# Earlier maxima in the two attentions of a fused two-layer block: units in fewer slots, negation, transposes and copy two slots sooner

## The chip, the cores and the metric

One core of a Trainium2 chip. The metric is the device time of one execution in microseconds. The kernel before took 2887.47 us in the median of three runs (2877.99 to 2896.80). The execution that was profiled took 2890.35 us, of which its span (first to last instruction) is 2888.5 us.

## The reference, cut to what matters

Two layers run on 32 sequences of 256 tokens with 128 features. Each layer normalises the tokens, runs an attention, adds the result, normalises again and runs a mixture of eight experts. The first attention is causal with 16 heads of 8; the second is a differential attention over 32 half heads of 4. The scores of both go through a softmax:

```python
dots = jnp.einsum('bnih,bnjh->bnij', q, k)
dots = jnp.where(mask, jnp.float32(-100000.0), dots)
attn = jax.nn.softmax(dots, axis=-1)
...
scores = jnp.einsum('bhtd,bhsd->bhts', q, k)
attn_w = jax.nn.softmax(scores.astype(jnp.float32), axis=-1).astype(q.dtype)
```

The softmax needs, for every query and head, the maximum over the keys before the exponentials. The change concerns when those maxima are computed and passed on.

## The kernel before, in words

**Steps and stages.** An attention is a software pipeline over the 32 sequences. In step `i` the stages work on different sequences: s1 normalises and projects sequence i+2, s2 computes the maxima of sequence i+1, s3 computes scores, exponentials and values of sequence i, s4 ends the attention of i-1 (output projection and residual), s5 routes sequence i-2 to the experts. Every engine has its own program, and `steps` (L321) runs the same numbering on each: four steps written out, a loop whose body holds three steps (27 steps in nine rounds), and the rest written out. Semaphores that count events (`Event`, `wait`) join the engines; in the loop the value that is waited for is computed from the loop's index.

**Slots.** A step has ten slots. `chunk` (L338) deals the maximum units of s2 to the slots: 12 units in the first attention, 32 in the second. A unit is a product on TensorE into one of three banks AB (`max_unit`, L817) and one reduction over it on VectorE (`maxima`, L1334; L1348). In the first attention units take one or two products and a mask; in the second one product at L823. VectorE does its other small work between the units (`between`, L1260), by slot and by place k in the slot.

**From maxima to scores.** When all units of a step are reduced, VectorE negates the maxima into NM in two bfloat16 parts (L1252 and twice L1256, after slot 8). TensorE transposes them (L983, slot 9) into bank MI, ScalarE copies them out to MTS (L696, slot 9), and in the next step SyncE writes them to memory and reads them back into rows of QS (L441, L444). They are the extra rows of the score product, so TensorE waits for that transfer (`e_min`, L901) in the slot of the first group of scores, ahead of that slot's first unit.

**One bank for many things.** All small products of a step share bank MI: the transposes of the group outputs at the start of a step (L886, copied out at L716), the normalised input's transposes (L917), projections, router logits (L949), the attention output's transposes (L957, copied at L662), the rank products (L966), the output projection (L974) and the transposed maxima (L983). `bank_free` makes TensorE wait until the last reader of the bank is done; `free` names that reader at the start of a step.

**SyncE's queue.** In each step SyncE issues, in this order: the maxima's write and read (L441, L444), modulation rows (L451), the three parts of the split queries and keys (L470), the key loads (L478) and the six query loads (L483).

**The input's chain.** VectorE takes the statistics (L1228, L1233) early in a step; in the second attention they follow the combine of the experts' output (L1479 to L1488, in slot 0). GpSimd turns them into an inverse deviation (L1560 to L1569), ScalarE normalises (L730), TensorE transposes (L917, slot 1 or 2). At the end of a step VectorE scales the residual (L1317), masks keys (L1330) and places the routed rows (from L1430 or L1450), and GpSimd adds the residual (L1662) and scatters the rows (L1680).

Of the kernel before, what the change touches and what calls it, by code (L numbers as in the profile page):

```python
# [13 lines left out]
ALU, ACT, AX = mybir.AluOpType, mybir.ActivationFunctionType, mybir.AxisListType  # L14

P = 128
D = 128
T = 256
QB = T // P
# [3 lines left out]
NC8 = 8  # L23
# [7 lines left out]
HEADS = [2, 4]  # L31
# [62 lines left out]
def wait(eng, event, L, b, k=None, own=None):  # L94

    value = event.at(L, b, k)
    if not isinstance(value, int) or value > 0:  # L100
        eng.wait_ge(event.sem, value)
        if own is not None and not isinstance(value, int):
            eng.sem_inc(own, 1)


def build(nc, NB, ins, out):
    ctx = ExitStack()
    with ctx:
# [17 lines left out]
        IDB = sb("IDB", [P, P], BF16)  # L126
# [27 lines left out]
        NM = sb("NM", [P, QB, 64], BF16)  # L154
        MTS = sb("MTS", [P, T], BF16)
# [162 lines left out]
        loop_first, loop_steps = 2, (NB - 4) // 3 * 3  # L318
        attn_w = ["Wq", "Wk", "Wv", "Wo"]

        def steps(eng, step):  # L321

            for i in range(-2, loop_first):
                step(i, i % 3)
            with eng.Fori(loop_first, loop_first + loop_steps - 2, 3) as i:
                for r in range(3):
                    step(i + r, (loop_first + r) % 3)
            for i in range(loop_first + loop_steps, NB + 2):
                step(i, i % 3)

# [6 lines left out]

        def chunk(L, s):  # L338

            per = [[0, 2, 4, 6, 8, 9, 10, 11, 12, 12], [0, 4, 8, 12, 16, 20, 24, 27, 30, 32]][L]  # L340
            return range(per[s], per[s + 1]) if s < 9 else range(0)

        def group_of(L, s):
# [232 lines left out]
        def _(act):  # L576
# [29 lines left out]
            def layer(L):  # L606
# [24 lines left out]
                def chores(i, ph, s):  # L631
# [23 lines left out]
                    if s1 and s == 3 and L == 1:  # L655
                        wait(act, e_qkps, L, i + 2)
                        wait(act, e_split, L, i + 1)
                        nc.scalar.activation(QK[:, :], MI[:, :], ACT.Copy).then_inc(e_qk.sem, 1)
                    if s4 and s == 7:
                        wait(act, e_aoT, L, i - 1)  # L660
                        wait(act, e_y, L, i - 2)
                        nc.scalar.activation(AOT[:, :], MI[:, 0:T], ACT.Copy).then_inc(e_aot.sem, 1)  # L662
# [25 lines left out]
                    if s1 and s == 5 - L:  # L688

                        wait(act, e_split, L, i + 2, 2)  # L690
                        nc.scalar.activation(PARTS[:, 1, :], RES[:, :], ACT.Copy).then_inc(e_split.sem, 1)
                    if s2 and s == 9:
                        wait(act, e_nmT, L, i + 1)
                        wait(act, e_mout, L, i)
                        n = 2 * HEADS[L] * NC8
                        nc.scalar.activation(MTS[0:n, :], MIB[0:n, 0:T], ACT.Copy).then_inc(e_mts.sem, 1)  # L696

                def numerators(i, G, part):

# [78 lines left out]
        def _(pe):  # L778
# [35 lines left out]
            def layer(L):  # L814
# [53 lines left out]
                def step(i, ph):  # L868
                    s1, s2, s3, s4, s5 = stages(i)

                    free = [(e_mts, i, None) if not isinstance(i, int) or 0 <= i < NB else
                            (e_yg, i - 2, None) if i >= NB else (e_v, i + 1, None) if i > -2 else None]

                    def bank_free():
                        if free[0]:
                            wait(pe, free[0][0], L, free[0][1], free[0][2])

                    def uses(event, b, k=None):
                        free[0] = (event, b, k)
# [12 lines left out]
                    for s in range(SLOTS):  # L892
# [53 lines left out]
                        if s5 and s == 5:  # L946
                            bank_free()
                            for q in range(QB):
                                m = mm(MI[:, NEXP * q:NEXP * q + NEXP], H2T[:, P * q:P * q + P], RWT[:, 2 * L, :],  # L949
                                       start=True, stop=True)  # L950
                            m.then_inc(e_lgps.sem, 1)
                            uses(e_lg, i - 2)
                        if s4 and s == 7:
                            bank_free()
                            wait(pe, e_ao, L, i - 1)
                            for q in range(QB):
                                m = nc.tensor.transpose(MI[:, P * q:P * q + P], AO[:, q, :], IDF)  # L957
                            m.then_inc(e_aoT.sem, 1)
                            uses(e_aot, i - 1)
# [10 lines left out]
                        if s4 and s == 8:  # L970
# [4 lines left out]
                                       start=True, stop=True)  # L975
                            m.then_inc(e_y.sem, 1)
                            uses(e_yg, i - 1)
                        if s2 and s == 9:
                            bank_free()
                            wait(pe, e_nm, L, i + 1, own=w_pe)  # L980
                            n = 2 * J * NC8
                            for q in range(QB):
                                m = nc.tensor.transpose(MIB[0:n, P * q:P * q + P], NM[:, q, 0:n], IDB[:, :])  # L983
                            m.then_inc(e_nmT.sem, 1)
                            uses(e_mts, i + 1)
                        if G is not None:
                            scores(i, ph, G, 2)
                        for u in units[1:2]:
# [110 lines left out]
        def _(dve):  # L1099
# [117 lines left out]
            def layer(L):  # L1217
# [17 lines left out]
                def step(i, ph):  # L1235
# [4 lines left out]
                    for s in range(SLOTS):  # L1240
                        units = list(chunk(L, s)) if s2 else []
                        for k in range(4):
                            for u in units[k:k + 1]:
                                maxima(i + 1, u)
                            between(i, ph, s, k)
                        if s2 and s == 8:

                            b = i + 1
                            wait(dve, e_amax, L, b)
# [505 lines left out]
```

## Time and profile before

| | us |
|---|---|
| median of three runs | 2887.47 |
| the profiled execution | 2890.35 |
| its span | 2888.5 |
| TensorE busy (matmul) | 2077.4 (72%) |
| VectorE busy | 1711.2 (59%) |
| ScalarE busy | 1392.9 (48%) |
| GpSimd busy | 1285.8 (45%) |

The profiled execution lies 2.88 us above the median of the runs. Busy shares are averages over stages with different limits: set-up to about 90 us, the first attention to about 920 us, the first experts to about 1340 us, the second attention to about 2700 us, then the second experts. In the rows, PE is TensorE, DVE VectorE, ACT ScalarE, POOL GpSimd and SP SyncE; a number such as L983 is the line of the kernel.

### The profile page before, as it was taken

How to read it: one execution, taken by the hardware profiler on the slowest of the kernel's cores; microseconds unless marked ns; L12 is line 12 of the kernel's file. 1: busy time of each engine (PE TensorE's matmuls, PEld its weight loads, DVE VectorE, ACT ScalarE, POOL GpSimd, SP SyncE). 2: the span in 40 equal slices, each digit the busy share in tenths (PEclk: the TensorE clock that was granted, in tenths of full speed). 3: DMA queues.
4: the chain of work that ended last, by engine and by line, in shares of the span. 5: the costliest groups of instructions: out<-in, count | busy, mean ns of one | idle time of the engine just before them, and what ended most of it. 6: DMA issues, size and time to landing. Idle time of an engine off the chain costs nothing.

```text
span 2888.5 us, 62342 instructions
## 1 busy us (share of the span) xinstructions
PE 2077.4 (72%) x16314; PEld 1246.1 (43%) x16391; DVE 1711.2 (59%) x4608; ACT 1392.9 (48%) x2969; POOL 1285.8 (45%) x1712
## 2 busy tenths in 40 slices
PE   3677777776776388885788778888888878888430
PEld 2454454554454277774333334443334333334220
DVE  3566666666665311111777777787777777776223
ACT  1344444444444133332466666666666666667210
POOL 1144444454444311112255556665565556555335
PEclk6898888989988699997799999999999999899675
DMA  7222222222222211111111122211211121111244
GB/s 223 56 61 66 73 58 71 72 59 71 72 58 60 54 53 54 54 54 53 49 49 49 43 59 56 57 45 47 59 55 49 45 56 54 42 45 35 71 123 96
DMA packets 181387, 180.78 MB, mean 63 GB/s; under 512 B 31570, under 2 KB 151522, under 8 KB 181104
## 3 DMA queue, kind: packets, MB, share of 16 engines
q1 hardware_dynamic: 168816, 153.18, 19.2%
q0 software_dynamic: 12288, 24.42, 3.2%
q8 instruction: 105, 1.72, 0.3%
q14 instruction: 178, 1.46, 0.2%
HBM read 115.85 MB, written 62.42 MB: 62 GB/s over the span
## 4 chain that ended last, share of the span: by engine, by line
PE 39%; issue 18%; DVE 13%; POOL 9%; DMA 7%; ACT 6%; SPq 2%; DVEq 2%; POOLq 1%; ACTq 1%; another core or an unknown queue 0%
PE OB L862 8%; PE CS L845 6%; PE AB L823 5%; PE CS L1035 4%; PE AB L1023 4%; DVE MX L1348 2%; POOL xs L1680 2%; PE MI L923 2%; POOL RSTD L1562 2%; DMA GY<-ys,GI 2%; ACT PT L709 1%; DMA parts_dram<-PARTS 1%; POOL QK L1633 1%; DVE KM L1330 1%; POOL RES L1636 1%
## 5 line engine op out<-in xcount | busy, mean ns | idle before, releaser
L1348 DVE TENSOR_REDUCE MX<-AB 128x2 f32<-128x512 f32 (+1 forms) x1408 | 945.4, 685 | 432.3 <-PE AB L823 274.3
L709 ACT ACTIVATE PT<-CS 128x512 f32<-128x512 f32 x1408 | 783.7, 600 | 303.1 <-PE CS L845 256.9
L845 PE MATMUL CS<-QS,KM 128*128 128x256 bf16 (+1 forms) x3072 | 561.1, 276 | 7.4 <-issue 3.7
L823 PE MATMUL AB<-KM,QS 96*128 96x512 bf16 x1024 | 413.2, 417 | 59.6 <-DMA QS<-max_dram 27.0
L862 PE MATMUL OB<-PT,VB 128*32 128x256 f32 (+1 forms) x6144 | 447.5, 383 | 6.3
L845 PEld LDWEIGHTS CS<-QS,KM 128*128 128x128 bf16 x3072 | 279.1, 103 | 232.4 <-ACT PT L709 71.7
L862 PEld LDWEIGHTS OB<-PT,VB 128*32 128x32 f32 x6144 | 140.1, 110 | 195.7 <-issue 137.6
L1504 DVE TENSOR_TENSOR OT<-CS,KM 128x256 f32<-128x256 f32 x71 | 30.1, 425 | 290.4 <-PE CS L1035 290.4
L1662 POOL TENSOR_TENSOR X<-X,YG 128x256 f32 (+1 forms) x64 | 54.0, 843 | 316.5 <-DVE YG L1317 316.5
L752 ACT ACTIVATE KM<-AB,BFC 128x256 f32<-128x256 f32 x214 | 89.5, 471 | 218.0 <-PE AB L1023 217.4
L823 PEld LDWEIGHTS AB<-KM,QS 96*128 96x128 bf16 x1024 | 104.6, 102 | 197.7 <-DVE MX L1348 107.6
L1643 POOL TENSOR_TENSOR RMS<-RMS,NHALF 128x32 f32<-128x32 f32 x32 | 174.4, 5449 | 5.4 <-POOL RMS L1641 4.9
L1712 POOL COPY KM<-WFC 128x512 f32 x71 | 43.6, 613 | 297.9 <-PE AB L1023 151.1
L1694 POOL DMA_INDIRECT GY<-ys,GIS x128 | 147.5, 1152 | 61.1 <-issue 32.9
L716 ACT ACTIVATE TOK<-MI 128x144 f32<-128x144 f32 x192 | 56.0, 292 | 242.9 <-PE MI L886 242.5
L1330 DVE TENSOR_SCALAR KM<-KU,CON 128x2048 bf16<-128x2048 bf16 x192 | 144.8, 770 | 41.3 <-DMA KU<-parts_dram 38.8
L886 PE MATMUL MI<-CON,OT 128*128 128x128 f32 x768 | 145.3, 320 | 28.0 <-issue 25.3
L1680 POOL DMA_INDIRECT xs<-H,SIDX x128 | 130.9, 1023 | 69.1 <-DVE SIDX L1441 34.9
L1023 PE MATMUL AB<-KM 128*128 128x256 f32 x428 | 111.9, 398 | 59.4 <-DVE KM L1513 59.4
L827 PE MATMUL AB<-KM,QS 96*128 96x256 bf16 x256 | 75.8, 397 | 107.3 <-DMA QS<-parts_dram 66.1
L1560 POOL TENSOR_SCALAR RSTD<-MV 128x2 f32<-128x2 f32 x128 | 29.2, 228 | 255.5 <-DVE MV L1233 250.5
L886 PEld LDWEIGHTS MI<-CON,OT 128*128 128x128 f32 x768 | 104.2, 163 | 82.6 <-issue 47.3
(258 smaller groups left out, 3722.5 us busy)
## 6 DMA issues: line engine op xcount, KB each, us to landing
parts_dram<-PARTS SPq DMA_DIRECT2D x192, 128.0 KB, 2.0
QS<-parts_dram SPq DMA_DIRECT2D x384, 64.0 KB
MB<-mod_dram SPq DMA_DIRECT2D x64, 320.0 KB, 3.3
KU<-parts_dram SPq DMA_DIRECT2D x64, 192.0 KB
KM<-xs SPq DMA_DIRECT2D x71, 128.0 KB, 2.0
ys<-OT SPq DMA_DIRECT2D x71, 128.0 KB, 1.7
KU<-parts_dram SPq DMA_DIRECT2D x64, 128.0 KB
X<-in_L_attn_x SPq DMA_DIRECT2D x8, 512.0 KB, 7.2
```

Source lines behind the costliest of these rows:

```text
L709: nc.scalar.activation(PT[:, (2 * G + kb) % 4, g0 * w:g1 * w], CS[n % 3][:, :], ACT.Exp).then_inc(e_exp.sem, 1)
L823: mm(bank[:, :].rearrange("p (j t) -> p j t", j=2), QS[0:ROWS, o, c, q * P:q * P + P], KM[0:ROWS, o, j:j + 2, c, :], start=True, stop=True ...
L845: x = mm(CS[n % 3][:, g * w:g * w + w], KM[:, o, j, c, kb * P:kb * P + P], QS[:, o, c, T - w:T], start=(g == 0), stop=bool(L), skip_group_ ...
L862: m = mm(OB[32 * g:32 * g + 32, (G % 2) * T + T - w:(G % 2) * T + T], VB[:, o, kb, head, :], PT[:, (2 * G + kb) % 4, g * w:g * w + w], sta ...
L886: m = nc.tensor.transpose(MI[:, P * x:P * x + P], OT[:, 2 * r + x // 2, P * (x % 2):P * (x % 2) + P], IDF)
L1023: m = mm(HB[(2 * r + k // 2) % 4][:, FT * (k % 2):FT * (k % 2 + 1)], WST[r % 2][:, P * k:P * k + P], XTT[r % 2], start=True, stop=True)
L1035: m = mm(YB[r % 2][:, D * a:D * a + D], HTT[r % 2][:, FT * k + P * a:FT * k + P * a + P], WPR[k // 2][:, bass.ds((e + k % 2 * NEXP) * D, D ...
L1330: v.tensor_scalar(KM[:, o, j, :, :], KU[:, :, :], CON[:, C_HM + 2 * L + j:C_HM + 2 * L + j + 1], None, ALU.mult).then_inc(e_km.sem, 1)
L1348: v.tensor_reduce(dst, src, AX.X, ALU.max).then_inc(e_amax.sem, 1)
L1643: g.tensor_tensor(RMS[:, :], RMS[:, :], NHALF[:, :], ALU.pow).then_inc(e_rms.sem, 1)
L1680: g.indirect_dma_start(dst[:, :], bass.IndirectOffsetOnAxis(SIDX[:, q, k:k + 1], 0), GX[:, q, :] if L else H2[:, q, :], None, bounds_check ...
L1694: g.indirect_dma_start(GY[:, q, k, :], None, ys0[:, :], bass.IndirectOffsetOnAxis(GIS[:, q, k:k + 1], 0), bounds_check=TILES0 * FT - 1, oo ...
```

## The change

Four edits. The maximum units go to the first six slots (first attention) or seven slots (second) of a step, by two or five per slot at first; on VectorE a slot's fourth and fifth unit are reduced one after the other at place 3. The negation follows slot 5 in the first attention and slot 6 in the second. The transposes and the copy stand in slot 7, ahead of those of the attention output in the same bank. At the start of a step the last reader of bank MI is now the scaled residual (`e_yg`) and no longer the copy of the maxima (`e_mts`). The loop's index is copied into a register of its own at the start of each looped step on every engine.

```diff
+        def own_index(eng, i, r):
+
+            reg = eng.alloc_register()
+            eng.reg_mov(reg, i)
+            return eng.snap(reg, min_val=loop_first + r, max_val=loop_first + loop_steps - 3 + r)
+
         def steps(eng, step):
...
-                    step(i + r, (loop_first + r) % 3)
+                    step(own_index(eng, i + r, r), (loop_first + r) % 3)
...
         def chunk(L, s):
 
-            per = [[0, 2, 4, 6, 8, 9, 10, 11, 12, 12], [0, 4, 8, 12, 16, 20, 24, 27, 30, 32]][L]
+            per = [[0, 2, 4, 6, 8, 10, 12, 12, 12, 12], [0, 5, 10, 15, 20, 25, 29, 32, 32, 32]][L]
...
+                    if s2 and s == 7:
+                        wait(act, e_nmT, L, i + 1)
+                        wait(act, e_mout, L, i)
+                        n = 2 * HEADS[L] * NC8
+                        nc.scalar.activation(MTS[0:n, :], MIB[0:n, 0:T], ACT.Copy).then_inc(e_mts.sem, 1)
                     if s4 and s == 7:
                         wait(act, e_aoT, L, i - 1)
...
-                    if s2 and s == 9:
-                        wait(act, e_nmT, L, i + 1)
-                        wait(act, e_mout, L, i)
-                        n = 2 * HEADS[L] * NC8
-                        nc.scalar.activation(MTS[0:n, :], MIB[0:n, 0:T], ACT.Copy).then_inc(e_mts.sem, 1)
...
-                    free = [(e_mts, i, None) if not isinstance(i, int) or 0 <= i < NB else
-                            (e_yg, i - 2, None) if i >= NB else (e_v, i + 1, None) if i > -2 else None]
+                    free = [(e_yg, i - 2, None) if not isinstance(i, int) or i >= 2 else
+                            (e_mts, i, None) if i >= 0 else (e_v, i + 1, None) if i > -2 else None]
...
+                        if s2 and s == 7:
+                            bank_free()
+                            wait(pe, e_nm, L, i + 1, own=w_pe)
+                            n = 2 * J * NC8
+                            for q in range(QB):
+                                m = nc.tensor.transpose(MIB[0:n, P * q:P * q + P], NM[:, q, 0:n], IDB[:, :])
+                            m.then_inc(e_nmT.sem, 1)
+                            uses(e_mts, i + 1)
                         if s4 and s == 7:
                             bank_free()
                             wait(pe, e_ao, L, i - 1)
...
-                        if s2 and s == 9:
-                            bank_free()
-                            wait(pe, e_nm, L, i + 1, own=w_pe)
...
                         for k in range(4):
-                            for u in units[k:k + 1]:
+                            for u in units[k:k + 1] if k < 3 else units[3:]:
                                 maxima(i + 1, u)
                             between(i, ph, s, k)
-                        if s2 and s == 8:
+                        if s2 and s == 5 + L:
```

## Rows read from the trace of the kernel before

**Rows 1.** Busy time of each engine by stage (x counts), clock, DMA share, GB/s.

```profile
90.00:920.00 830.00, 616.89 (x5367) 411.91 (x5441) 554.11 (x1640) 381.32 (x821) 377.54 (x586) 0.89 0.24 65
1340.00:2700.00 1360.00, 1078.28 (x8597) 515.83 (x8597) 995.62 (x2498) 841.59 (x1757) 752.71 (x916) 0.91 0.19 50
```

**Rows 2.** Who waited for whom, second attention: us in total, times, longest.

```profile
DVE MX L1348 <- PE AB L823: 274.3, 376, 4.3
...
PE MI L983 <- DVE NM L1256: 45.5, 31, 6.0
...
PE AB L823 <- DMA QS<-max_dram: 27.0, 21, 2.1
```

**Rows 3.** TensorE in order of time, one step: start, us, instruction, idle before.

```profile
2029.37 0.39 PE L823 MATMUL AB<-KM,QS 96*128 96x512 bf16 x1
2029.60 0.38 PE L845 MATMUL CS<-QS,KM 128*128 128x256 bf16 x2
...
2033.14 0.38 PE L957 MATMUL MI<-CON,AO 128*128 128x128 f32 x2
2034.39 0.20 PE L966 MATMUL MI<-OHS,LTB 128*128 128x8 bf16 x2 [0.87 <-ACT AOT L662]
...
2037.97 0.71 PE L974 MATMUL MI<-WOT,AOT 128*128 128x128 f32 x4 [0.41 <-DVE RC L1424]
...
2041.87 0.27 PE L983 MATMUL MI<-IDB,NM 128*64 128x128 bf16 x2 [1.50 <-DVE NM L1256]
...
2047.38 0.39 PE L823 MATMUL AB<-KM,QS 96*128 96x512 bf16 x1 [1.58 <-DVE MX L1348]
...
2053.02 0.69 PE L917 MATMUL MI<-CON,XN 128*128 128x128 f32 x2 [1.99 <-ACT XN L730]
```

**Rows 4.** VectorE, SyncE's queue and GpSimd in order of time, first attention.

```profile
594.99 0.69 DVE L1306 TENSOR_TENSOR PARTS<-RES,PARTS 128x512 bf16<-128x512 f32 x1 [0.77 <-ACT PARTS L691]
...
600.59 2.62 SPq L483 DMA_DIRECT2D QS<-parts_dram  x6
603.40 0.32 SPq L441 DMA_DIRECT2D max_dram<-MTS  x1
...
607.72 0.97 POOL L1680 DMA_INDIRECT xs<-H,SIDX  x1 [0.30 <-issue]
608.21 0.24 DVE L1233 BATCH_NORM_AGGREGATE MV<-ST 128x2 f32<-128x6 f32 x2
...
608.75 0.23 POOL L1560 TENSOR_SCALAR RSTD<-MV 128x2 f32<-128x2 f32 x1
```

**Rows 5.** VectorE and GpSimd in order of time, the step of rows 3.

```profile
2032.59 0.17 DVE L1395 TENSOR_REDUCE M<-LG 128x2 f32<-128x16 f32 x1
...
2040.12 1.13 DVE L1252 TENSOR_SCALAR NM<-MX 128x64 bf16<-128x64 f32 x1
2040.35 0.73 POOL L1662 TENSOR_TENSOR X<-X,YG 128x256 f32 x1
2041.29 0.44 DVE L1256 SCALAR_TENSOR_TENSOR NM<-MX,NM 128x32 bf16<-128x32 f32 x2
...
2043.99 1.29 DVE L1348 TENSOR_REDUCE MX<-AB 128x2 f32<-128x512 f32 x2
```

**Rows 6.** Groups of instructions, both attentions: busy us, mean ns, idle before.

```profile
L1252 DVE TENSOR_SCALAR NM<-MX 128x32 bf16<-128x32 f32 x31 | 7.1, 229 | 0.0
L1252 DVE TENSOR_SCALAR NM<-MX 128x64 bf16<-128x64 f32 x32 | 24.8, 775 | 0.0
L696 ACT ACTIVATE MTS<-MI 64x256 bf16<-64x256 bf16 x32 | 12.1, 377 | 38.7 <-PE MI L983 38.7
```

**Rows 7.** ScalarE in order of time, the step of rows 3.

```profile
2033.94 0.39 ACT L662 ACTIVATE AOT<-MI 128x256 f32<-128x256 f32 x1
```

**Rows 8.** Busy time by stretch, columns as in rows 1; the clock is third last.

```profile
2018.30:2050.00 31.70, 26.69 (x235) 13.16 (x235) 26.27 (x70) 21.60 (x47) 18.49 (x17) 1.00 0.24 66
2052.50:2059.30 6.80, 6.28 (x31) 2.48 (x32) 2.58 (x5) 2.71 (x6) 3.93 (x8) 0.50 0.00 0
```

More of the change, by code:

```diff
@@ L977, in step @@
                             uses(e_yg, i - 1)
-                        if s2 and s == 9:
-                            bank_free()
-                            wait(pe, e_nm, L, i + 1, own=w_pe)
[L981 to L985, printed above, removed]
                         if G is not None:
```

## The prediction

> **What bounds the kernel now.** I read the stage table first, then the list of waits, then the order of time on single engines. The first attention takes 830 us and the second 1360 us of the span, with TensorE busy for 617 and 1078 us: both are repeated steps in which no engine is full, so a step is a ring of waits, and the change is worth what it moves on that ring [rows 1]. In the second attention VectorE waits 274.3 us for the products whose maxima it takes, while TensorE waits 45.5 us in 31 pieces for the negated maxima and 27.0 us in 21 pieces for their trip through memory [rows 2]. The last two are what the change seems to aim at.
>
> One step in order of time shows whether they are on the ring. TensorE projects the output at 2037.97, waits 1.50 us for the negation at 2041.87, then 1.58 us for slot 1's first unit at 2047.38, then 1.99 us for the next normalised input at 2053.02 [rows 3]. (That second wait is printed against VectorE; the same place in other steps is the wait for the maxima's transfer.) All three lie in the 15.05 us from 2037.97 to 2053.02. What sets that stretch is not TensorE but VectorE: residual product, key masks, negation, routing, then maxima mixed with combine and statistics, and from there GpSimd and ScalarE to the normalised input. So TensorE's first two waits there are mostly time that it would otherwise spend in front of the third. The rest of the step, from normalised input to output projection, is TensorE's: VectorE waits for it, and what TensorE loses there is lost.
>
> In the first attention the ring is another one. The last scatter ends at 608.69 (607.72 and 0.97), the inverse deviation starts at 608.75, and the statistics that it also needs were done at 608.45 [rows 4]. The transfer of the maxima leaves at 603.40, right behind the six query loads issued from 600.59 for 2.62 us [rows 4]: SyncE's queue is in order, so sooner maxima leave no sooner there.
>
> **The change, step by step, second attention (32 steps).** Signs: plus is longer.
>
> a) Negation leaves VectorE's part of the ring. It runs from 2040.12 to 2041.73 there, with a mean of 0.775 us for its first instruction [rows 5, 6]. But in the first attention the same instruction, at half the columns, takes 0.229 us [rows 6], and in this step it lies over GpSimd's residual add at 2040.35 for 0.73 us and ends at 2041.25, after it [rows 5]. So part of the price is a stall that the next key mask may inherit. Bounds: 1.4 us gained, or 0.6 us if the stall moves. I take -1.0, between them, since the mask is slowed only if it starts while the add runs. The Trainium skill, "SBUF — State Buffer", section "Who interferes with whom", holds that a VectorE and a GpSimd instruction that need the shared port pair exclude each other for a whole instruction. By that rule the stall moves and the term is -0.6; the trace agrees as far as the row shows the end of the one after the end of the other.
>
> b) One more maximum stands ahead of the statistics in slot 0 (five instead of four, the fifth before the combine ends): two in a row take 1.29 us, so some 0.6 us each [rows 5]. +0.6.
>
> c) TensorE has 22 units instead of 24 in slots 2 to 8, since 10 and not 8 lie in slots 0 and 1, beside the wait for the input. A unit holds its queue for 0.23 us (2029.37 to 2029.60) [rows 3]. -0.45. Bound: nothing, if VectorE's five per slot hold up the three product banks.
>
> d) The new wait. In slot 7 TensorE asks for the negation ahead of the attention-output transposes. VectorE does it after slot 6, whose last instruction ends at 2032.76 (2032.59 and 0.17) [rows 5]. Add 0.7 us of negation (0.229 and two overlapping followers, doubled columns) and it is ready at 2033.46. TensorE is at that point at 2033.14, less two units that leave slot 7 (0.45), so 2032.7 [rows 3]. Three extra units in slots 2 to 4 shift both alike. Wait with its semaphore: +0.9. Bounds: 0, if VectorE runs ahead; 1.8, if the negation costs what it does now and the five units leave VectorE behind. Everything in TensorE's queue is behind it: transposes, rank products, scores and values of slots 7 to 9, and ScalarE's exponentials after them.
>
> e) The two transposes (0.27 us [rows 3]), a copy of 0.377 us [rows 6] and two hops from engine to engine now stand between the wait and the output transposes, as they share one bank. A hop is 0.06 us (the copy that ends at 2034.33 releases 2034.39) [rows 3, 7]: 0.8, and 0.1 for a ScalarE still in an exponential: +0.9 (0.7 to 1.1). At the end of a step they cost nothing.
>
> f) The wait of 0.87 us for the copied attention output at 2034.39 [rows 3] comes from ScalarE being in exponentials until 2033.94 [rows 7]; after a pause ScalarE is free: -0.4 (0 to -0.4).
>
> g) The wait of 0.41 us for the counters at 2037.97 [rows 3] has a maximum in front of it that is gone: -0.4 (0 to -0.4).
>
> Sum -1.0 + 0.6 - 0.45 + 0.9 + 0.9 - 0.4 - 0.4 = +0.15 us a step, 32 steps: +5 us. The sooner transfer I cost at nothing: its cover is VectorE's own order of work, dense from 2043.99 on [rows 5]. On SyncE it moves past nothing; query loads are ahead of it in both versions.
>
> **First attention (31 steps).** Two maxima leave the part of VectorE's work behind the third part of the split; the rank products take a similar time on, waiting for the maxima's copy. At best the scatters come 0.8 us sooner, but the statistics, which hang on the query loads, bound the gain: 608.75 less 608.45 and a hop, 0.15 us in two of three steps: -3 us. VectorE waits 0.77 us for the split at 594.99 [rows 4], so the earlier maxima fit ahead of it; without that cover, 0.3 us a step, +9.
>
> **Loop index.** Each engine gets a register move per step and forms its wait values anew. No row shows these. The nearest is the hop of 0.06 us, in which a sequencer does no more than see a semaphore: one such pause in each of 54 looped steps is 3 us, six of them 20 us. Most are formed while the engine waits anyway: I take +2, bounds 0 and +20.
>
> Altogether +5 - 3 + 2 = +4 on the profiled 2890.35 us; the median of the runs, 2887.47, is 2.9 lower, so **2891 us**. Bounds of all terms in the second attention: -1.35 us a step (-43) to +2.9 (+93).
>
> **Rivals.** *The negation is early enough.* VectorE waits for products through most of slots 2 to 6 [rows 2], so it could be done before TensorE asks. Then d is 0, a is -1.4 and e is 0.7: -1.35 a step, 2843 us with the rest; against it speaks that the negation is ordered behind slot 6's routing, and TensorE has only two score groups between. Chance 0.20. *The transfer was the bound.* Its 27.0 us and some of the 45.5 [rows 2] come off: about 2855 us. For it: the waits exist; against: the input's 1.99 us stands behind them. 0.07. *The pause in slot 7 takes TensorE's clock down.* Ahead of 2053.02 it had waited 1.99 us, and from 2052.5 to 2059.3 the granted clock was 0.50 (1.2 GHz); after the 0.87 us of slot 7 it stayed at 1.00 (2.4 GHz) [rows 3, 8]. My waits in slot 7 add up to 0.9 + 0.6 + 0.5 = 2.0 us, broken by transposes; it decides from the point where they act as one pause like that before the input. Price: some 3.4 us of work at half speed, 1.7 us a step, 54 us: 2945 us. For it the size, against it the matmuls between. 0.28. The Trainium skill, "TensorE: Matmul & The Clock Gate", section "What's actually happening", has the low clock as the default and activity as what lifts it; by that rule the rival's time holds whenever the pause is long enough. *The change does not do what it says* is, for the first attention's transfer, part of the forecast.
>
> **Numbers.** Forecast 0.45, rivals 0.20, 0.07 and 0.28. One per cent, 29 us, is about what a measurement tells from no change. The forecast's bounds put 0.02 of its chance faster and 0.03 slower, and 0.02 of each rival's falls within: faster 0.02 + 0.18 + 0.05 = 0.25, slower 0.03 + 0.26 = 0.29, same 0.46. Range 2842 to 2948: it reaches to the first rival and the clock rival and leaves out about half of each one's spread. The likeliest case alone: 2865 to 2915.
>
> **What would show it.** Right: the negation's wait at TensorE appears in slot 7, near 0.9 us; waits for the maxima's transfer vanish; the wait for the normalised input stays or grows; the first attention keeps its length within 10 us. Wrong: no wait in slot 7 (first rival), an input wait that shrinks with the transfer's (second), a granted clock of 0.50 behind slot 7 (third), or a step of the first attention that changes by over 0.3 us.

## The result and the profile after

The changed kernel takes **2950.94 us** in the median of four runs (2942.43 to 2954.03) against 2882.73 us for the kernel before (four runs): ratio 1.0233, 95% interval 1.0188 to 1.0277. It is slower by 68 us where 2891 us were forecast, and lies 3 us above the range; the rival nearest to it is the one of TensorE's clock (2945 us). The profiled execution took 2948.57 us, its span 2946.7 us.

The loss is in the second attention. Over 24 whole steps of it, from one sequence's normalised-input transposes to the same 24 steps on, this is the table of stretches of before and then of after (columns: stretch, its length, busy time and count of TensorE matmuls, weight loads, VectorE, ScalarE and GpSimd, TensorE's granted clock, DMA share, GB/s):

```profile
1528.00:2510.50 982.50, 801.07 (x6457) 387.52 (x6457) 749.40 (x1896) 630.88 (x1320) 572.34 (x697) 0.93 0.19 51
```

```profile
1532.90:2566.30 1033.40, 846.57 (x6457) 398.42 (x6457) 754.69 (x1897) 629.39 (x1320) 563.82 (x697) 0.89 0.19 49
```

A step grew from 982.5 / 24 = 40.94 to 43.06 us. Both stretches hold the same 6457 matmuls. TensorE's busy time rose by 45.5 us, its idle time (length less busy) only from 181.4 to 186.8 us. So TensorE hardly waited longer; its matmuls ran longer. The granted clock says why: added up over the trace's clock record, 5.7 us of a step ran at 0.50 (1.2 GHz) before and 9.2 us after. An estimate from that: the other 3.5 us at half speed cost 1.8 us a step, 42 us in 24 steps. The first attention moved by little: 26 steps took 707.7 us before and 710.4 after.

The list of TensorE's waits over the second attention of after, against [rows 2] (total us, times, longest):

```profile
PE AB L829 <- DVE MX L1354: 64.2, 177, 0.8
PE MI L923 <- ACT XN L736: 60.8, 32, 15.9
PE MI L964 <- DVE NM L1262: 38.6, 30, 2.1
...
PE MI L971 <- ACT MTS L669: 18.8, 30, 0.9
...
PE MI L980 <- ACT AOT L673: 15.3, 31, 1.0
```

The 27.0 us for the maxima's trip through memory [rows 2] are gone. In their place stand waits of the units for VectorE's reductions (L829), and two waits ahead of the attention output's transposes in slot 7: for the negation (L964) and for the copy of the maxima out of the shared bank (L971). One step of after in order of time, answering to [rows 3] (start, us, instruction, idle time before it and what ended it):

```profile
1983.12 0.27 PE L964 MATMUL MI<-IDB,NM 128*64 128x128 bf16 x2 [1.30 <-DVE NM L1262]
1984.02 0.43 PE L971 MATMUL MI<-CON,AO 128*128 128x128 f32 x2 [0.63 <-ACT MTS L669]
1984.93 0.20 PE L980 MATMUL MI<-OHS,LTB 128*128 128x8 bf16 x2 [0.48 <-ACT AOT L673]
...
2002.98 0.39 PE L829 MATMUL AB<-KM,QS 96*128 96x512 bf16 x1 [0.59 <-DVE MX L1354]
2003.71 0.39 PE L829 MATMUL AB<-KM,QS 96*128 96x512 bf16 x1 [0.34 <-DVE MX L1354]
2006.50 0.69 PE L923 MATMUL MI<-CON,XN 128*128 128x128 f32 x2 [1.45 <-ACT XN L736]
```

Three pauses, 2.41 us together, stand within 3.1 us of slot 7, from 1981.82 to 1984.93. Another group of pauses ends with the wait for the normalised input at 2006.50. The granted clock behind each of the two, answering to [rows 8]:

```profile
1985.40:1988.80 3.40, 3.40 (x24) 1.18 (x24) 0.96 (x3) 1.92 (x4) 0.21 (x1) 0.50 0.18 48
...
2005.90:2012.70 6.80, 6.20 (x30) 2.20 (x31) 3.32 (x6) 2.34 (x6) 3.90 (x8) 0.50 0.02 4
```

Both stretches ran at 0.50. Before, the single pause of slot 7 left the clock at 1.00 [rows 8]. The step that follows this one kept 1.00 behind its slot 7 with nearly the same three pauses (1.19, 0.63 and 0.48 us). Over the 24 steps, from 2 us ahead of slot 7's rank products to 8 us behind them, the clock record has time at 0.50 in none of the steps before and in 15 after.

### The profile page after: what moved, and what is told of

It is laid out like the page before. It is cut to its first block, busy times and chain, and to the rows that moved or that the text cites. A ratio compares the mean times of both kernels' runs of the same rounds, so it can differ in the third digit from the quotient of the medians.

```text
span 2946.7 us, 63696 instructions
## 1 busy us (share of the span) xinstructions
PE 2159.8 (73%) x16390; PEld 1257.8 (43%) x16391; DVE 1707.6 (58%) x4608; ACT 1387.2 (47%) x2969; POOL 1279.9 (43%) x1712
## 4 chain that ended last, share of the span: by engine, by line
PE 44%; issue 17%; DVE 11%; POOL 9%; DMA 5%; ACT 5%; SPq 2%; DVEq 2%; POOLq 1%; ACTq 0%
PE OB L868 9%; PE CS L851 7%; PE AB L829 5%; PE CS L1041 4%; PE AB L1029 4%; DVE MX L1354 2%; PE MI L929 2%; POOL xs L1686 2%; DMA GY<-ys,GI 1%; POOL RSTD L1568 1%; PE AB L840 1%; PE MI L923 1%; ACT XN L736 1%; PE MI L988 1%; DVE KM L1336 1%
## 5 line engine op out<-in xcount | busy, mean ns | idle before, releaser
L1354 DVE TENSOR_REDUCE MX<-AB 128x2 f32<-128x512 f32 (+1 forms) x1408 | 916.9, 683 | 363.9 <-PE AB L829 195.1
L829 PE MATMUL AB<-KM,QS 96*128 96x512 bf16 x1024 | 408.3, 425 | 86.4 <-DVE MX L1354 64.2
L868 PE MATMUL OB<-PT,VB 128*32 128x256 f32 (+1 forms) x6144 | 456.8, 394 | 0.2
L829 PEld LDWEIGHTS AB<-KM,QS 96*128 96x128 bf16 x1024 | 106.4, 104 | 238.4 <-DVE MX L1354 163.6
L1510 DVE TENSOR_TENSOR OT<-CS,KM 128x256 f32<-128x256 f32 x71 | 30.2, 425 | 291.0 <-PE CS L1041 291.0
L1336 DVE TENSOR_SCALAR KM<-KU,CON 128x2048 bf16<-128x2048 bf16 x192 | 154.0, 833 | 73.9 <-DMA KU<-parts_dram 69.3
L1700 POOL DMA_INDIRECT GY<-ys,GIS x128 | 138.5, 1082 | 61.2 <-issue 32.9
L744 ACT ACTIVATE OT<-OB 128x512 f32<-128x512 f32 x192 | 115.1, 600 | 73.4 <-PE OB L868 73.1
```

The costliest lines, as they stand in the source:

```text
L829: mm(bank[:, :].rearrange("p (j t) -> p j t", j=2), QS[0:ROWS, o, c, q * P:q * P + P], KM[0:ROWS, o, j:j + 2, c, :], start=True, stop=True ...
L868: m = mm(OB[32 * g:32 * g + 32, (G % 2) * T + T - w:(G % 2) * T + T], VB[:, o, kb, head, :], PT[:, (2 * G + kb) % 4, g * w:g * w + w], sta ...
L1336: v.tensor_scalar(KM[:, o, j, :, :], KU[:, :, :], CON[:, C_HM + 2 * L + j:C_HM + 2 * L + j + 1], None, ALU.mult).then_inc(e_km.sem, 1)
L1354: v.tensor_reduce(dst, src, AX.X, ALU.max).then_inc(e_amax.sem, 1)
L1700: g.indirect_dma_start(GY[:, q, k, :], None, ys0[:, :], bass.IndirectOffsetOnAxis(GIS[:, q, k:k + 1], 0), bounds_check=TILES0 * FT - 1, oo ...
```

## Experiments

Theory A: the pauses in slot 7, and with them the granted clock, are the loss. Theory B: the new deal is the loss, since five units in slots 0 and 1 make TensorE wait for VectorE. Theory C: the copied loop index is. In the tables, "step" and "idle" are taken from the stretch of 24 steps of the second attention as above.

### The parts of the change, one after the other

**Index alone.**

```diff
...
-                    step(i + r, (loop_first + r) % 3)
+                    step(own_index(eng, i + r, r), (loop_first + r) % 3)
```

> The kernel before with the loop index copied into a register of its own for each of the three unrolled steps, and nothing else of the change. Theory A (TensorE's granted clock: the three pauses in slot 7 and the wait ahead of the normed-row transposes lower it) and theory B (five units in slots 0 and 1 make TensorE wait for VectorE's maxima) both expect no change: 2883 us, within 10 us. Theory C (the copied index costs time on every engine at every step) expects 2900 us or more.

Measured: 2894.64 us, ratio 1.0048 (1.0027 to 1.0068), some 13 us. None of the theories had that. It is clear of the noise, small, and spread thin: 0.12 us a step in the second attention and 0.24 in the first.

**Index and new deal.** The copied index stays in this and the following kernels, except where the kernel before is named.

```diff
-            per = [[0, 2, 4, 6, 8, 9, 10, 11, 12, 12], [0, 4, 8, 12, 16, 20, 24, 27, 30, 32]][L]
+            per = [[0, 2, 4, 6, 8, 10, 12, 12, 12, 12], [0, 5, 10, 15, 20, 25, 29, 32, 32, 32]][L]
...
-                            for u in units[k:k + 1]:
+                            for u in units[k:k + 1] if k < 3 else units[3:]:
```

> The kernel before with the copied index and the new deal of the units alone (12 by slot 6, 32 by slot 7); negation in slot 8, transposes and copy of the maxima in slot 9 as before. Theory A expects 2875 to 2900 us and, in the second attention, low clock (granted 0.50) close to the 5.7 us a step of before, since slot 7 has no new pause. Theory B expects most of the 68 us: 2925 to 2950 us, with TensorE's units waiting for VectorE's maxima ahead of the normed-row transposes and low clock behind it.

Measured: 2890.82 us, ratio 1.0023 (1.0002 to 1.0044). Theory B as the main cause falls: the median lies 4 us under that of the index alone. Two parts are behind that: a step of the second attention is 0.24 us longer (table below), while 26 steps of the first take 702.3 us, 11.7 less than with the index alone (714.0). The low clock of the second attention had risen more than theory A said, to 6.7 us a step, with idle time going down.

**Index, deal and early negation.**

```diff
-                        if s2 and s == 8:
+                        if s2 and s == 5 + L:
```

> As the run with the new deal, with the negation of the maxima moved as well (slot 5 of the first attention, slot 6 of the second); transposes and copy still in slot 9, so that slot 7 has no wait for the negation. Theory A expects no more than the run with the deal alone plus 5 us, and perhaps less, since the transposes in slot 9 then find the negation done (about 1.2 us a step less waiting, up to 35 us). Theory B expects the same as the deal alone, 2925 us or more.

Measured: 2868.44 us, ratio 0.9948 (0.9929 to 0.9968), **faster than before** and in theory A's bounds. The list of waits of this kernel (stretch 1530 to 2510 us) has one row left for the maxima's transfer, and none for the negation:

```profile
PE AB L829 <- DMA QS<-max_dram: 3.6, 6, 1.2
```

The same row stands at 20.3 us before in that stretch and at 13.3 us with index and deal. So the deal and the early negation had nearly emptied the wait that the move of transposes and copy aims at, and that move (with the bank's new last reader, which belongs to it), the only thing that this kernel lacks of the change, costs 2950.94 - 2868.44 = 82 us. The stretches of 24 steps for these three, in order:

```profile
1533.40:2518.90 985.50, 804.04 (x6457) 393.23 (x6457) 750.31 (x1896) 631.83 (x1320) 569.65 (x698) 0.93 0.19 51
```

```profile
1523.60:2514.70 991.10, 816.25 (x6456) 390.71 (x6456) 759.05 (x1897) 625.82 (x1320) 566.12 (x700) 0.92 0.20 51
```

```profile
1516.60:2498.70 982.10, 825.46 (x6456) 390.25 (x6456) 753.78 (x1897) 625.04 (x1320) 564.81 (x700) 0.91 0.20 52
```

| kernel | step, us | idle in 24 steps | busy in 24 steps | clock |
|---|---|---|---|---|
| before | 40.94 | 181.4 | 801.1 | 0.93 |
| index | 41.06 | 181.5 | 804.0 | 0.93 |
| index, deal | 41.30 | 174.9 | 816.3 | 0.92 |
| index, deal, negation | 40.92 | 156.6 | 825.5 | 0.91 |
| whole change | 43.06 | 186.8 | 846.6 | 0.89 |

Down to the fourth row the change wins 24.8 us of idle time and gives 24.4 us of it back as slower matmuls. The last part loses on both counts: 30.2 us idle, 21.1 us busy, together 51.3 us in 24 steps, or 68 of the 82 us in 32 steps.

### The pause and the clock in slot 7

**Changed kernel, the wait for the negation filled.**

```diff
                             bank_free()
+                            if L == 1:
+                                for f in range(5):
+                                    mm(MI[:, :].rearrange("p (j t) -> p j t", j=4), IDB[:, :], MAB[:, :, :],
+                                       start=True, stop=True, skip_group_check=True)
                             wait(pe, e_nm, L, i + 1, own=w_pe)
```

> The changed kernel with five matmuls of 512 columns, whose result is thrown away, in TensorE's queue right ahead of its wait for the negation in slot 7 of the second attention (work is added; the output is the same). The pause of 1.3 us is then filled and the waits are otherwise as they were. Theory A1 (half of the loss of slot 7 is the granted clock behind its pause, half is the time waited) expects 2 us a step less at granted 0.50 and about 1 us a step, 25 to 32 us in all: 2912 to 2930 us. Theory A2 (the waiting itself is the whole loss; the clock follows it and costs nothing of its own) expects no change: 2942 to 2956 us.

Measured: 2927.9 us, ratio 1.0177 (1.0132 to 1.0223), inside A1's times and outside A2's; the gain, 23 us, is a little under the 25 to 32 that A1 named. Here is slot 7 in order of time, and the 24 steps (the trace has most of the added matmuls on record, not all: 95 of 120 here):

```profile
2024.24 1.03 PE L963 MATMUL MI<-MAB,IDB 128*128 128x512 bf16 x4
2025.51 0.27 PE L968 MATMUL MI<-IDB,NM 128*64 128x128 bf16 x2 [0.24 <-DVE NM L1266]
2026.41 0.43 PE L975 MATMUL MI<-CON,AO 128*128 128x128 f32 x2 [0.63 <-ACT MTS L669]
```

```profile
1536.00:2544.30 1008.30, 849.25 (x6552) 405.10 (x6576) 753.83 (x1896) 628.40 (x1320) 564.11 (x696) 0.92 0.19 50
```

The transposes still come when the negation is done; only what TensorE does meanwhile is different. A step is 42.01 us instead of 43.06, and 6.9 us of it run at 0.50 instead of 9.2; behind slot 7 the low clock is left in 6 of the 24 steps instead of 15. That is the clock's share of the pause for the negation, apart from the waiting: 25.1 us in 24 steps, about half of what the whole change lost there (50.9).

**Transposes and copy of the maxima behind the positions, still in slot 7.**

```diff
-                        if s2 and s == 7:
-                            bank_free()
-                            wait(pe, e_nm, L, i + 1, own=w_pe)
...
                             uses(e_pos, i - 2, 2)
+                        if s2 and s == 7:
+                            bank_free()
+                            wait(pe, e_nm, L, i + 1, own=w_pe)
...
```

ScalarE's two copies change places likewise.

> The changed kernel with transposes and copy of the maxima still in slot 7, but behind the attention output's transposes and the positions, no longer ahead of them. The negation is then done when TensorE reaches them. If the pause for the negation is what slot 7 costs (1.3 us a step and the clock behind it), most of the loss goes: 2870 to 2900 us. If it is the third use of one PSUM bank in slot 7 with its hand-over to ScalarE and back (0.6 us for each), the loss stays: 2930 us or more.

Measured: 3012.28 us, ratio 1.0473 (1.0424 to 1.0522), the worst of all, where the second expectation had only "2930 us or more". The negation is done by then, as hoped, but the shared bank is now handed over from the positions, whose counters VectorE reads late. The list of waits, stretch 1530 to 2510 us:

```profile
PE MI L981 <- DVE RC L1430: 45.5, 22, 4.6
```

Two us a step, longer than the wait that it replaced. But 24 steps of the second attention take 1047.8 us, only 14.4 more than with the whole change. Most of the 61 us by which this run is slower than that lie in the first attention, whose 26 steps take 755.7 us against 710.4:

```profile
145.93:901.64 755.71, 559.08 (x4541) 365.40 (x4602) 465.17 (x1431) 321.43 (x702) 343.20 (x522) 0.86 0.23 63
```

TensorE waits there 27.5 us for the same counters and 24.3 us for the routing that the positions need, both now ahead of the maxima's transposes; how much of the 45 us comes from that was not separated. So another place in the bank's order puts other waits in front of the maxima, and the run does not price the negation's wait by itself.

**Changed kernel, a bank of its own for the transposed maxima.**

```diff
+        MXB = AB[2][:, :].bitcast(BF16)
...
-                                m = nc.tensor.transpose(MIB[0:n, P * q:P * q + P], NM[:, q, 0:n], IDB[:, :])
+                                m = nc.tensor.transpose(MXB[0:n, P * q:P * q + P], NM[:, q, 0:n], IDB[:, :])
```

> The changed kernel with the transposes of the maxima in slot 7 written to a PSUM bank of their own (the third bank of scores for maxima, empty by then), so that the attention output's transposes no longer wait until ScalarE has copied the maxima; the wait for the negation stays. If the hand-over of the one shared bank is the second half of what slot 7 costs (0.63 us a step), 0.6 to 0.9 us a step come back, with some of the clock: 2915 to 2932 us. If the copies are merely shifted, so that the attention output's transposes start sooner and the positions then wait the 0.6 us longer for ScalarE, no change: 2942 to 2956 us.

The unit that next takes this bank waits for ScalarE's copy. Measured: 2901.12 us, ratio 1.006 (1.0039 to 1.0082), a larger gain than expected (50 us, of 19 to 36). The same place in order of time, and the 24 steps:

```profile
1997.93 0.27 PE L966 MATMUL AB<-IDB,NM 128*64 128x128 bf16 x2 [1.21 <-DVE NM L1263]
1998.13 0.44 PE L972 MATMUL MI<-CON,AO 128*128 128x128 f32 x2
1999.05 0.21 PE L981 MATMUL MI<-OHS,LTB 128*128 128x8 bf16 x2 [0.47 <-ACT AOT L674]
```

```profile
1511.30:2518.20 1006.90, 833.10 (x6456) 393.33 (x6456) 753.77 (x1897) 626.52 (x1320) 561.58 (x697) 0.91 0.20 50
```

The 0.63 us for the copy are gone and no wait took their place: 13.0 us less idle and 13.5 us less busy time than the whole change, with the low clock behind slot 7 left in 3 of the 24 steps instead of 15. The expectation had left out most of the clock and all of the first attention, where the same hand-over stands in each step and 26 steps fall from 710.4 to 697.7 us. So of the 82 us that the move cost, the hand-over of the shared bank accounts for 50, its share of the clock included; 33 us over the early negation remain, and the wait for the negation is the one pause of slot 7 that the move added and this run keeps.

**Own bank, and both pauses filled**, the one for the negation and the one for the normalised input (next section).

```diff
+                            if L == 1:
+                                for f in range(5):
...
                             wait(pe, e_nm, L, i + 1, own=w_pe)
...
+                            if L == 1:
+                                for f in range(7):
...
                             wait(pe, e_xn, L, i + 2)
```

> The run with a bank of its own, with five added matmuls ahead of the wait for the negation in slot 7 and seven ahead of the wait for the normed rows in slot 2 (second attention). If what slot 7 costs is waiting plus clock and nothing else, this comes close to the kernel with the early negation and the seven matmuls, 2809 us, plus the 1.3 us a step for the negation: 2830 to 2865 us. If the transposes in slot 7 cost something else, 2880 us or more.

Measured: 2840.3 us, ratio 0.9857 (0.9804 to 0.9911), inside the first expectation. Its 24 steps, and those of the kernel with the early negation and the seven matmuls that it was held against (below):

```profile
1507.90:2466.80 958.90, 834.22 (x6697) 411.15 (x6744) 753.77 (x1897) 623.95 (x1320) 569.19 (x697) 0.97 0.20 53
```

```profile
1506.10:2439.10 933.00, 807.07 (x6602) 394.04 (x6626) 750.79 (x1897) 620.74 (x1320) 572.36 (x701) 0.97 0.20 54
```

At the same clock and nearly the same idle time (124.7 and 125.9 us) the difference of 25.9 us is 1.08 us a step, about what the added matmuls take in the negation's wait (1.03 us in the row of 2024.24 above). That leaves little else that slot 7 could cost in these steps.

### The clock away from the change

**Kernel before, the wait for the normalised input filled**, nothing of the change in it.

```diff
                             bank_free()
+                            if L == 1:
+                                for f in range(7):
+                                    mm(MI[:, :].rearrange("p (j t) -> p j t", j=4), IDB[:, :], MAB[:, :, :],
+                                       start=True, stop=True, skip_group_check=True)
                             wait(pe, e_xn, L, i + 2)
```

> The kernel before with seven matmuls of 512 columns, whose result is thrown away, put in TensorE's queue ahead of its wait for the normed rows in slot 2 of the second attention (its work is added; the output is the same). Theory A (what TensorE does in that wait sets its clock behind it) expects the 5.7 us a step at granted 0.50 to fall by 3 us or more and the time by 1.5 us a step, about 48 us: 2820 to 2850 us. The rival (the normed rows' chain through ScalarE and the transfer is the bound, TensorE catches up in any case) expects 2873 to 2893 us; if the added matmuls delay the transposes, slower by up to 1.5 us a step, 2930 us.

Measured: 2850.09 us, ratio 0.9895 (0.9865 to 0.9924), at the upper edge of A (0.09 us above it) and outside both rivals. The 24 steps:

```profile
1526.80:2470.90 944.10, 801.05 (x6602) 395.24 (x6625) 748.96 (x1896) 629.52 (x1320) 570.68 (x695) 0.97 0.20 54
```

TensorE's busy time on record is that of before (801.05 and 801.07 us) with 145 matmuls more in the records (of 168 added): the useful ones have become faster by about as much as the others take. A step is 39.34 us, with 2.1 us of it at 0.50.

**Early negation and the same seven matmuls.**

```diff
+                                for f in range(7):
...
                             wait(pe, e_xn, L, i + 2)
```

> The kernel with the new deal and the early negation, transposes and copy in slot 9, and with the seven matmuls ahead of the wait for the normed rows in slot 2 of the second attention. If the two gains add up (13 us and 31 us): 2830 to 2845 us, and 3.5 us a step less at granted 0.50 than the same kernel without them. If the new deal's units, which wait for VectorE's maxima right ahead of that place, take the clock down before the added matmuls begin, the gain is under half of it: 2855 us or more.

Measured: **2809.3 us**, ratio 0.9766 (0.9722 to 0.9809). The two gains don't only add up (59 us against the same kernel without the matmuls, where 31 were expected): the early negation's own loss of clock is undone too. The normalised-input transposes show it directly (durations of one, least, median, most; before, early negation, early negation with the seven):

```profile
L917 PE MATMUL MI<-CON,XN x50: 272/330/477, 1528.0 to 2510.7; 128*128 128x128 f32 x50
```

```profile
L923 PE MATMUL MI<-CON,XN x52: 272/421/476, 1516.6 to 2536.3; 128*128 128x128 f32 x52
```

```profile
L927 PE MATMUL MI<-CON,XN x54: 272/274/422, 1506.1 to 2513.4; 128*128 128x128 f32 x54
```

**The same, with eight matmuls ahead of slot 0's wait in the first attention.**

```diff
+                        if L == 0 and s == 0 and s2 and s3:
+                            wait(pe, e_amax, L, i + 1, 0)
+                            for f in range(8):
+                                mm(AB[0][:, :].rearrange("p (j t) -> p j t", j=4), IDB[:, :], MAB[:, :, :],
+                                   start=True, stop=True, skip_group_check=True)
                         if s == 0 and s2:
                             wait(pe, e_qs, L, i + 1)
```

> The kernel of the run before this one with eight matmuls of 512 columns more, ahead of TensorE's wait for the queries of the next block in slot 0 of the first attention (into a bank of maxima that has been read). If the clock is worth as much there (6.7 us a step at granted 0.50, of which the wait for the queries starts about half), 1 to 1.5 us a step, 25 to 40 us more than the run before: 2795 to 2815 us. If the first attention is set by the chain of the parts' transfer, which TensorE's clock doesn't shorten, no change against the run before it.

Measured: 2811.58 us, ratio 0.977 (0.9727 to 0.9814), no change against 2809.3. Twenty-six steps of the first attention without and with them:

```profile
146.60:843.60 697.00, 523.20 (x4542) 348.84 (x4603) 468.55 (x1430) 322.30 (x702) 338.70 (x521) 0.89 0.24 68
```

```profile
147.20:846.10 698.90, 530.92 (x4733) 349.81 (x4811) 467.09 (x1431) 323.45 (x702) 339.38 (x522) 0.96 0.24 68
```

The clock rose from 0.89 to 0.96 and the steps stayed as long: there the ring runs through the transfers, as the second expectation had it. TensorE's wait for the queries' transfer (stretch 150 to 800 us) fell from 72.6 to 36.2 us, its place taken by the matmuls, and the next wait, for the maxima's transfer, rose from 5.0 to 23.8. The clock is a cost where TensorE's work is on the ring, and none where it is not.

### The deal

**Early negation, units dealt 4, 4, 5, 5, 5, 5, 4**, first with the seven matmuls, then without any.

```diff
-  [0, 5, 10, 15, 20, 25, 29, 32, 32, 32]
+  [0, 4, 8, 13, 18, 23, 28, 32, 32, 32]
```

> The kernel with new deal, early negation and the seven matmuls (2809 us), with the second attention's units dealt 4, 4, 5, 5, 5, 5, 4 over slots 0 to 6 instead of 5, 5, 5, 5, 5, 4, 3. If the fifth unit in slots 0 and 1 makes TensorE wait for VectorE's maxima (1.95 us a step in that run) and delays the statistics of the rows to be normed, 0.3 to 0.8 us a step come back: 2785 to 2800 us. If the later end of the maxima only moves that wait to slots 5 and 6, 2804 to 2820 us.

> The kernel with the early negation (transposes and copy in slot 9, 2868 us), without any added matmuls, with the second attention's units dealt 4, 4, 5, 5, 5, 5, 4 over slots 0 to 6. If the fifth unit in slots 0 and 1 is what makes TensorE wait and delays the statistics, the 0.9 us a step that this deal brought beside the added matmuls come here too: 2835 to 2850 us. If it brought them only because the added matmuls fill the longer wait for the normed rows behind it (which then grows from 1.45 towards 2 us a step, with low clock behind it), 2860 to 2875 us.

Measured: **2783.8 us** with them, ratio 0.9655 (0.9604 to 0.9707), the best of all and below its own expectation by a us; 2833.97 us without, ratio 0.9805 (0.9778 to 0.9832). The 24 steps without them, against the row of the early negation above:

```profile
1514.50:2467.40 952.90, 796.46 (x6457) 387.39 (x6457) 738.20 (x1896) 623.23 (x1320) 567.93 (x695) 0.93 0.20 53
```

Idle time is 156.4 us, as with five units in front (156.6); the whole 29 us of these 24 steps are busy time, at a clock of 0.93 instead of 0.91. The first expectation missed the time by a us (2835 to 2850) with a reason that is only half right. The waits for VectorE's maxima shrank, from 40.3 to 24.0 us in the stretch 1530 to 2510, but the wait for the normalised input grew by as much, from 34.8 to 50.6, as the second expectation had it, and the wait for the maxima's transfer came back, from 3.6 to 13.1; what was won is the clock. Which of the many short waits of slots 0 and 1 brings the clock down was not separated.

## Why the prediction was wrong

**The waits came near the sum, but their price did not.** The forecast had +0.15 us a step in the second attention, from waits and queue time at full speed; idle time rose by (186.8 - 181.4) / 24 = 0.22. The other 1.9 us of each step are matmuls at the lower clock. The step that failed is the decision at the end of the rivals: that the pauses of slot 7, "broken by transposes", would not act as one like that before the input, so that the sum had the clock behind them at nothing. They did, in 15 of 24 steps: around slot 7 the low clock rose from nothing to 2.4 us a step, added up over the clock record. The remaining 1.1 of the 3.5 us lie later in the step, up to the input's transposes and behind them, where the new deal had put its waits; the sum had no term for those either. The mechanism stood there with a chance of 0.28 and belonged in the sum. That its price, 1.7 us a step and 2945 us, came so near is in part luck: it had 3.4 us behind each slot 7, where 2.4 came, and the rest came from elsewhere.

The agreement in waiting is a balance of larger parts. The deal and the early negation took (181.5 - 156.6) / 24 = 1.04 us a step off the idle time, where a to c had -0.85; the move of transposes and copy put 1.26 back, where d to g had +1.0. In the length of a step, clock included, these are -0.14 and +2.14.

The Trainium skill, "TensorE: Matmul & The Clock Gate", section "What's actually happening", has the low clock as the default, which activity lifts; the runs agree, since matmuls that compute nothing raised the granted clock of 24 steps of the kernel before from 0.93 to 0.97.

Term by term, for the second attention:

- *a, negation off VectorE's ring (-1.0):* mis-sized. With the early negation alone a step went from 41.30 to 40.92, -0.38, and that holds the wait in slot 9 too (idle time fell by 0.76 a step, and half of that went back into slower matmuls). The greater part of the stall moved. Groups on VectorE, stretch 1530 to 2510 us (count, busy us, mean ns, idle before), before and then with the early negation:

```profile
L1330 DVE TENSOR_SCALAR KM<-KU,CON 128x2048 bf16<-128x2048 bf16 x96 | 71.7, 747 | 0.0
...
L1252 DVE TENSOR_SCALAR NM<-MX 128x64 bf16<-128x64 f32 x24 | 20.3, 844 | 0.0
```

```profile
L1336 DVE TENSOR_SCALAR KM<-KU,CON 128x2048 bf16<-128x2048 bf16 x96 | 81.4, 869 | 26.2 <-DMA KU<-parts_dram 23.6 <-PE CS L851 2.4
...
L1258 DVE TENSOR_SCALAR NM<-MX 128x64 bf16<-128x64 f32 x24 | 7.1, 294 | 0.0
```

  The negation's first instruction lost 13.2 us in 24 steps and the key masks gained 9.7. In 22 of the 24 steps a pair of masks lies over GpSimd's residual add and takes some 1.88 us, where an undisturbed pair takes 1.41; before, no mask was slowed like that. The 23.6 us that the masks wait for their keys are not the negation's: with the deal alone they are 23.2 already. The Trainium skill's rule on the shared port ("SBUF — State Buffer", "Who interferes with whom"), by which the term was to be -0.6, is borne out as to the stall: it passes on to the next instruction that lies over the add.
- *b and c, the deal (+0.6 - 0.45 = +0.15):* 0.24 measured with the clock in it. But the better deal, which takes the fifth unit out of slots 0 and 1, makes a step 1.22 us shorter (40.92 to 39.70), twice the +0.6 of b, and by the clock instead of by VectorE's time (the idle time is the same).
- *d, the wait for the negation (+0.9):* 1.30, within its bounds. Its own working gives 0.8 (2033.46 less 2032.7, and a hop of 0.06), not 0.9.
- *e, transposes, copy and hops (+0.9):* 0.27 and 0.63, right as waiting. That the shared bank makes TensorE wait was seen; that the wait would join the pauses in front and behind was not priced, and a bank of its own gave back 1.10 us a step, half of it as clock.
- *f and g (-0.4 each):* right. The wait for the copied attention output fell from 0.87 to 0.48, the one for the counters went.
- *The sooner transfer at nothing:* not contradicted. With the better deal its wait came back (3.6 to 13.1 us) in a kernel that was 34 us faster; no run moves the transfer alone.
- *First attention (-3 us):* +2.7 us in 26 steps, within the 10 us named, but by luck: in the profiled executions the index added 6.3 us, the deal took 11.7 off, the negation added 1.4 and the move 6.7.
- *Loop index (+2, bounds 0 to +20):* some 13, inside the bounds and six times the term.

Of the signs named in advance, the negation's wait in slot 7, the vanished transfer waits and the nearly unchanged first attention came, and of the signs of being wrong the clock of 0.50 behind slot 7; the wait for the normalised input shrank (1.99 [rows 3] to 1.45) where it was to stay or grow, since TensorE now spends that time waiting for units in front of it.

## What to carry to other kernels

Price a wait on TensorE twice: by its length, and by the granted clock of the stretch behind it, if TensorE's work there is on the ring; compare busy time at an equal count of matmuls to see which of the two was paid. Before moving a whole chain sooner, see which link empties the wait at its end: here the deal and the negation did, and the moved transposes bought 3.6 us of a transfer's wait at a cost of 82. Before putting one more product into a shared bank, count the hand-over: here it was 50 of those 82 us. Where a pause can't be removed, matmuls into a free bank can keep the clock up, and here they paid only in the attention where TensorE was on the ring.

## What the runs showed of the hardware

Several pauses of 0.5 to 1.3 us with short matmuls between them can bring the granted clock to 0.50 like one longer pause (rows at 1983.12 to 1985.40), in 15 of 24 steps. Discarded matmuls cost next to nothing in recorded busy time where they restored the clock (801.05 us with 145 more on record, against 801.07). A register copy per looped step on each engine, which no row of an engine shows, made this kernel 0.5% slower (1.0027 to 1.0068).
